# An expert layer's output with tokens on the rows: activations as weights, and the bias as a matmul

## The diff under test

The second layer's operands trade places: 125 tokens' activations are stationary and 128 columns of `w2` stream, so that the tokens are on the output's rows at once. The bias, which now lies along the row, comes by a first matmul of contraction 2: two rows of ones against two rows that hold the high and the low bf16 part of all experts' biases. These parts are made once on VectorE before the rows begin. The turn and its PSUM round trip are gone, and the residual enters with the first expert's weighted output. On ScalarE the Gelu of the output reads 256 columns of 125 partitions and adds no bias.

```diff
-            sp.dma_start(biases[1], b2).then_inc(s_bias, 16)
+            sp.dma_start(biases[1], b2.rearrange("e d -> (e d)").partition_broadcast(2)).then_inc(s_bias, 16)
...
 # ScalarE
-                act.activation(eo[:, k, :], ps_e[k][:, 0:T], ACT.Gelu, bias=b2_sel[:, k, b:b + 1]).then_inc(s_eo, 1)
+                act.activation(eo[0:P, k, :], ps_e[k][0:P, 0:NT * D], ACT.Gelu).then_inc(s_eo, 1)
...
 # VectorE, once
-            dve.tensor_copy(b2_sel[:].rearrange("p k b -> p (k b)"), ps_r[:, 128:128 + TOPK * B]).then_inc(s_rv, 1)
+            dve.tensor_copy(b2_high[:], b2_rows).then_inc(s_b2, 1)
+            dve.tensor_copy(ones_b[:], ones[0:2, 0:P]).then_inc(s_b2, 1)
+            dve.wait_ge(s_b2, 2)
+            dve.tensor_tensor(b2_low[:], b2_rows, b2_high[:], ALU.subtract).then_inc(s_b2, 1)
+            dve.tensor_scalar(b2_one[:], b2_high[:], identf[0:2, 0:1], None, ALU.mult).then_inc(s_b2, 1)
+            dve.wait_ge(s_b2, 4)
+            dve.scalar_tensor_tensor(b2_two[:], b2_low[:], identf[0:2, 1:2], b2_one[:], ALU.mult, ALU.add).then_inc(s_b2, 1)
...
 # VectorE, each row
-                    dve.tensor_scalar(y0[:], eo[:, 0, :], weight_bc[:, 0, b:b + 1], None, ALU.mult).then_inc(s_y, 1)
+                    dve.scalar_tensor_tensor(y0[0:P, :], eo[0:P, 0, :], weight, h_ring[0:P, b % H_RING, :],
+                                             ALU.mult, ALU.add).then_inc(s_y, 1)
                     return
...
-                dve.scalar_tensor_tensor(y[:], eo[:, 1, :], weight_bc[:, 1, b:b + 1], y0[:], ALU.mult,
-                                         ALU.add).then_inc(s_y, 1)
-            def finish(b):
...
-                dve.tensor_tensor(out_sb[0:P, :], ps_y[0:P, 0:NT * D], h_ring[0:P, b % H_RING, :], ALU.add).then_inc(s_o, 1)
+                dve.scalar_tensor_tensor(out_sb[0:P, :], eo[0:P, 1, :], weight, y0[0:P, :], ALU.mult,
+                                         ALU.add).then_inc(s_o, 1)
...
 # TensorE, each row and expert
-                for c in range(HC):
-                    for n, (wp, part) in enumerate(((0, hid_h), (0, hid_l), (1, hid_h))):
-                        last = pe.matmul(ps_e[k][:, 0:T], ws[:, e, wp, HID + c * D:HID + (c + 1) * D], part[:, k, c, :],
-                                         start=(c == 0 and n == 0), stop=(c == HC - 1 and n == 2))
+                for t in range(NT):
+                    dst = ps_e[k][0:P, t * D:(t + 1) * D]
+                    pe.matmul(dst, ones_b[:], b2_two[:, bass.ds(e * D, D)], start=True, stop=False)
+                    for c in range(HC):
+                        for n, (wp, part) in enumerate(((0, hid_h), (0, hid_l), (1, hid_h))):
+                            last = pe.matmul(dst, part[:, k, c, t * P:(t + 1) * P],
+                                             ws[:, e, wp, HID + c * D:HID + (c + 1) * D],
+                                             start=False, stop=(c == HC - 1 and n == 2))
                 last.then_inc(s_e, 1)
-            def finish(b):
-                pe.wait_ge(s_y, b * 2 + 2)
...
-                for t in range(NT):
-                    last = pe.transpose(ps_y[0:P, t * D:(t + 1) * D], y[:, t * P:(t + 1) * P], identf[:])
-                last.then_inc(s_yt, 1)
```

More of the change, by code:

```diff
@@ L835, in experts_phase @@
         ones, iota = fills
-        b1f, b2f = biases
+        b1f, b2_rows = biases
         h_ring = sb("h_ring", [D, H_RING, NT * D])
@@ L853, in experts_phase @@
         b1_sel = sb("b1_sel", [D, HC, TOPK, B])
-        b2_sel = sb("b2_sel", [D, TOPK, B])
         hid = sb("hid", [D, TOPK, HC, T])
@@ L861, in experts_phase @@
         hid_l = sb("hid_l", [D, TOPK, HC, T], BF16)
-        eo = sb("eo", [D, TOPK, T])
-        y0 = sb("y0", [D, T])
-        y = sb("y", [D, T])
+        eo = sb("eo", [D, TOPK, NT * D])
+        y0 = sb("y0", [D, NT * D])
         out_sb = sb("out_sb", [D, NT * D])
+        ones_b = sb("ones_b", [2, P], BF16)
+        b2_high, b2_low = sb("b2_high", [2, E * D], BF16), sb("b2_low", [2, E * D], BF16)
+        b2_one, b2_two = sb("b2_one", [2, E * D], BF16), sb("b2_two", [2, E * D], BF16)
         s_hrow = [sem(f"h_row_back{i}") for i in range(H_RING)]
+        s_b2 = sem("output_bias_parts")
         s_zero, s_oh = sem("zero_made"), sem("choice_spread")
@@ L871, in experts_phase @@
         s_h, s_hid, s_hh, s_hl = sem("hidden"), sem("hidden_gelu"), sem("hidden_hi"), sem("hidden_lo")
-        s_e, s_eo, s_y, s_yt, s_o, s_w_out = (sem(n) for n in (
-            "expert_out", "expert_gelu", "weighted", "weighted_turned", "out_ready", "out_written"))
+        s_e, s_eo, s_y, s_o, s_w_out = (sem(n) for n in (
+            "expert_out", "expert_gelu", "weighted", "out_ready", "out_written"))
         block = ctx.enter_context(nc.Block())
@@ L919, in output @@
                 act.wait_ge(s_e, s + 1)
-                if b > 0:
-                    act.wait_ge(s_y, s - 1)
-                act.activation(eo[:, k, :], ps_e[k][:, 0:T], ACT.Gelu, bias=b2_sel[:, k, b:b + 1]).then_inc(s_eo, 1)
-            act.wait_ge(s_rv, 18)
+                if b > 0 and k == 0:
+                    act.wait_ge(s_y, b)
+                elif b > 0:
+                    act.wait_ge(s_o, b)
+                act.activation(eo[0:P, k, :], ps_e[k][0:P, 0:NT * D], ACT.Gelu).then_inc(s_eo, 1)
+            act.wait_ge(s_rv, 17)
             run_rows(hidden, output)
@@ L990, in output @@
                 dve.wait_ge(s_eo, s + 1)
+                weight = weight_bc[0:P, k, b:b + 1]
                 if k == 0:
+                    dve.wait_ge(s_hrow[b % H_RING], 16 * (b // H_RING + 1))
                     if b > 0:
-                        dve.wait_ge(s_y, s)
-                    dve.tensor_scalar(y0[:], eo[:, 0, :], weight_bc[:, 0, b:b + 1], None, ALU.mult).then_inc(s_y, 1)
+                        dve.wait_ge(s_o, b)
+                    dve.scalar_tensor_tensor(y0[0:P, :], eo[0:P, 0, :], weight, h_ring[0:P, b % H_RING, :],
+                                             ALU.mult, ALU.add).then_inc(s_y, 1)
                     return
-                dve.wait_ge(s_y, s)
-                if b > 0:
-                    dve.wait_ge(s_yt, b)
-                dve.scalar_tensor_tensor(y[:], eo[:, 1, :], weight_bc[:, 1, b:b + 1], y0[:], ALU.mult,
-                                         ALU.add).then_inc(s_y, 1)
-            def finish(b):
-                dve.wait_ge(s_yt, b + 1)
-                dve.wait_ge(s_hrow[b % H_RING], 16 * (b // H_RING + 1))
+                dve.wait_ge(s_y, b + 1)
                 if b > 0:
                     dve.wait_ge(s_w_out, 16 * b)
-                dve.tensor_tensor(out_sb[0:P, :], ps_y[0:P, 0:NT * D], h_ring[0:P, b % H_RING, :], ALU.add).then_inc(s_o, 1)
-            run_rows(hidden, output, finish)
+                dve.scalar_tensor_tensor(out_sb[0:P, :], eo[0:P, 1, :], weight, y0[0:P, :], ALU.mult,
+                                         ALU.add).then_inc(s_o, 1)
+            run_rows(hidden, output)
         @block.tensor
@@ L1034, in _ @@
             for c in range(HC):
-                pe.matmul(ps_y[:, c * TOPK * B:(c + 1) * TOPK * B], b1f[:, c * D:(c + 1) * D], onehot_t[:],
-                          start=True, stop=True)
-            pe.matmul(ps_r[:, 128:128 + TOPK * B], b2f[:], onehot_t[:], start=True, stop=True).then_inc(s_r, 1)
+                last = pe.matmul(ps_y[:, c * TOPK * B:(c + 1) * TOPK * B], b1f[:, c * D:(c + 1) * D], onehot_t[:],
+                                 start=True, stop=True)
+            last.then_inc(s_r, 1)
             pe.wait_ge(s_idx, 16)
@@ L1061, in output @@
                     pe.wait_ge(s_eo, s - 1)
-                for c in range(HC):
-                    for n, (wp, part) in enumerate(((0, hid_h), (0, hid_l), (1, hid_h))):
-                        last = pe.matmul(ps_e[k][:, 0:T], ws[:, e, wp, HID + c * D:HID + (c + 1) * D], part[:, k, c, :],
-                                         start=(c == 0 and n == 0), stop=(c == HC - 1 and n == 2))
-                last.then_inc(s_e, 1)
-            def finish(b):
-                pe.wait_ge(s_y, b * 2 + 2)
-                if b > 0:
-                    pe.wait_ge(s_o, b)
-                for t in range(NT):
-                    last = pe.transpose(ps_y[0:P, t * D:(t + 1) * D], y[:, t * P:(t + 1) * P], identf[:])
-                last.then_inc(s_yt, 1)
+                if b == 0 and k == 0:
+                    pe.wait_ge(s_b2, 5)
+                for t in range(NT):
[6 more added lines that the diff above has]
+                                             start=False, stop=(c == HC - 1 and n == 2))
+                last.then_inc(s_e, 1)
             e = [*load_choices(0), *load_choices(2)]
@@ L1080, in choices_ahead, with run_rows @@
                     e.extend(load_choices(b + 4))
-            run_rows(lambda b, k, s: hidden(b, k, s, e[s]), lambda b, k, s: output(b, k, s, e[s]), finish, choices_ahead)
-def run_rows(hidden, output, finish=None, ahead=None):
```

(10 more changed lines are left out.)

## The computation

```python
for k in range(2):                            # the two chosen experts
    e = chosen[b, k]
    hidden = gelu(h_norm[b] @ w1[e] + b1[e])  # (250, 128) @ (128, 512)
    eo = gelu(hidden @ w2[e] + b2[e])         # (250, 512) @ (512, 128)
    out[b] += weight[b, k] * eo               # out[b] starts as h[b], the residual
```

## Where the time went without the edit

| what | before |
|---|---|
| median of 3 runs | 1139.57 us (1139.33 to 1139.57) |
| the profiled execution, its span | 1139.23 us, 1137.4 us |
| TensorE busy, whole span | 1074.7 us (94%) |
| TensorE, VectorE, ScalarE busy, 800 to 1120 us | 320.00, 275.01, 233.87 us of 320.00 |
| granted TensorE clock, 800 to 1120 us | 1.00 |
| second layer's matmuls, 128 x 250, high and low part | 270 and 268 ns each from issue to end |
| weight loads: 128 x 128, and with 125 columns (attention) | 96 to 98 ns, and 137 ns |

### Its profile

How to read it: one execution, slowest core, us unless ns; L and a number is a source line. 1 busy time by engine, 2 the same in 40 slices (tenths; PEclk the granted TensorE clock), 3 DMA queues, 4 the chain that set the end, 5 groups by cost and what they waited for, 6 DMA issues and landing times. The chain is left out here.

```text
span 1137.4 us, 31156 instructions
## 1 busy us (share of the span) xinstructions
PE 1074.7 (94%) x10460; PEld 885.7 (78%) x10460; DVE 938.3 (82%) x2414; ACT 811.5 (71%) x1995; POOL 251.6 (22%) x465
## 2 busy tenths in 40 slices
PE   2799999999999999999999999968999999999997
PEld 1577787777777877877877877737888888888886
DVE  4678888888888888898888888736888888888887
ACT  4377777777777777777777777735777777777775
POOL 2234243334324233333324324100000000000000
PEclk9899999999999999999999999978999999999999
DMA  2222332322322332322232232110111111111111
GB/s 56 78 79 70 93 82 68 100 70 79 86 77 73 91 85 68 97 71 74 81 88 83 70 93 71 52 33 10 48 49 49 50 47 47 47 48 48 50 50 38
DMA packets 89382, 75.38 MB, mean 66 GB/s; under 512 B 42880, under 2 KB 81928, under 8 KB 89232
## 3 DMA queue, kind: packets, MB, share of 16 engines
q1 hardware_dynamic: 89232, 73.39, 23.2%
HBM read 40.08 MB, written 32.77 MB: 64 GB/s over the span
## 5 line engine op out<-in xcount | busy, mean ns | idle before, releaser
L542 DVE TENSOR_REDUCE mx<-ps_s 125x2 f32<-125x500 f32 x512 | 345.4, 676 | 90.3 <-PE ps_s L696 86.0
L427 ACT ACTIVATE pt<-ps_st 125x500 f32<-125x500 f32 x512 | 302.3, 592 | 29.0 <-PE ps_st L718 29.0
L914 ACT ACTIVATE hid<-ps_h,b_sel 128x250 f32<-128x250 f32 x512 | 198.1, 470 | 60.2 <-PE ps_h L1054 59.6
L716 PE MATMUL ps_st<-stacks 100*125 100x250 bf16 x1024 | 233.0, 280 | 5.3 <-ACT pt L427 0.3
L696 PE MATMUL ps_s<-stacks 96*125 96x250 bf16 x1024 | 196.4, 274 | 5.4 <-DVE mx L542 3.4
L718 PE MATMUL ps_st<-diag,identb 125*125 125x125 bf16 x1024 | 197.7, 219 | 0.0
L1054 PE MATMUL ps_h<-xt_all,ws 128*128 128x250 bf16 x1536 | 186.6, 271 | 0.0
L1064 PE MATMUL ps_e<-hid_h,ws 128*128 128x250 bf16 x1024 | 185.2, 270 | 0.4 <-DVE hid_l L987 0.4
L1054 PEld LDWEIGHTS ps_h<-xt_all,ws 128*128 x1536 | 149.8, 98 | 15.9 <-issue 0.2
L716 PEld LDWEIGHTS ps_st<-stacks 100*125 100x125 bf16 x1024 | 139.8, 137 | 27.6 <-ACT pt L427 20.9
L987 DVE TENSOR_TENSOR hid_l<-hid,hid_h 128x1000 bf16<-128x1000 f32 x128 | 153.7, 1201 | 4.4
(11 more groups left out here) (136 smaller groups left out, 1621.2 us busy)
## 6 DMA issues: line engine op xcount, KB each, us to landing
scratch<-parts SPq DMA_DIRECT2D x64, 250.0 KB, 3.2
stacks<-scratch SPq DMA_DIRECT2D x128, 125.0 KB, 2.7
stacks<-scratch SPq DMA_DIRECT2D x128, 62.5 KB, 2.8
h_rows<-h_all SPq DMA_DIRECT2D x64, 125.0 KB
h_ring<-h_rows SPq DMA_DIRECT2D x64, 125.0 KB
out_h<-out_sb SPq DMA_DIRECT2D x64, 125.0 KB
wf<-in_w SPq DMA_DIRECT2D x16, 256.0 KB, 3.8
x_raw<-in_x SPq DMA_DIRECT2D x16, 125.0 KB, 3.0
```

The costliest lines, as they stand in the source:

```text
L427: act.activation(pt[0:P, h, :, :].rearrange("p a t -> p (a t)"), ps_st[h % 2][0:P, 0:NT * T], ACT.Exp, scale=LAMBDA).then_inc(s_exp, 1)
L542: dve.tensor_reduce(mx[0:P, h * NT:(h + 1) * NT], ps_s[h % 2][0:P, 0:NT * T].rearrange("p (a t) -> p a t", a=NT), AX_X, ALU.max).then_inc( ...
L716: pe.matmul(dst, head(1, row, h, ROWS_ALL, t * P, P), head(0, row, h, ROWS_ALL, 0, T), start=True, stop=True)
L914: last = act.activation(hid[:, k, c, :], ps_h[2 * k + half][:, j * T:(j + 1) * T], ACT.Gelu, bias=b1_sel[:, c, k, b:b + 1])
```

## Timing with the edit

New time over old: 1.0645, so slower.

The changed kernel takes 1213.28 us (1212.81 to 1213.90), where the one before, beside it, takes 1139.57 us: a ratio of 1.0645 with a 95% interval of 1.0627 to 1.0664, or 74 us more.

What follows compares the result with a forecast made beforehand. TensorE was taken to bound the experts' stage; second layer +4.5 us, start about +1 and end about -1.4 summed to +4 us, hence 1143 us, range 1134 to 1164, with a 0.53 chance of slower.

Steps and rivals of the forecast that it cites:

- the right engine: Experts' stage: TensorE sets the pace, its matmuls without gaps, while VectorE and ScalarE find idle time in every row.
- The price of 58 ns: Second layer: a short matmul of 128 columns costs 58 ns, its weight load hidden, judged from attention-stage matmuls.
- The step that failed: Second layer: all 52 matmuls, 4 for the bias included, priced at 58 ns, 3.02 us a row.
- The risk stated on the slow side: Second layer: a short matmul with a register-chosen address takes 65 ns to issue, giving about 1165 us.
- the predicted row: Experts' stage: a row of 5.53 us whose second layer costs 3.02 instead of 2.95 us, +4.5 us over 64 rows.
- The way to the other side: Second layer: short matmuls follow every 55.5 ns, the layer costs 2.89 us, the time is about 1135 us.
- The start and the end: Bias parts made on VectorE before the first rounding, about +1 us; last turn lost at the end, about -1.4 us.
- the -1.4 us for the end: End of the kernel: the last turn is lost, about -1.4 us.
- VectorE's work for a row: Experts' stage: VectorE gets lighter by about 0.3 us a row, which buys nothing, since it wasn't the limit.

## Afterwards

### Why the prediction was wrong

The main cause, outright: the bias matmul contracts 2 rows and stands between matmuls that contract 128, and each such visit stalls TensorE for 0.28 us beyond the matmul's own 58 ns. There are four visits a row, 1.13 us, and over the 63 intervals between rows that is 71 of the 74 us lost. With the contraction padded to 128 rows of mostly zeros, and the rest of TensorE's work unchanged, the kernel took 1146.75 us instead of 1213.28.

- The prediction (1143 us, range 1134 to 1164) named the right engine: TensorE sets the pace, and the other engines wait. That held, with TensorE busy for 380.00 of 380.00 us between 800 and 1180 us.
- The price of 58 ns for a second-layer matmul of 128 columns with its load of 125 columns held: ten steps in 0.58 us.
- The step that failed was to price the four bias matmuls like these, 52 x 0.058 = 3.02 us a row for the second layer. The 48 others did cost 58 ns; the four bias matmuls cost 0.34 us each, so the second layer took 48 x 0.058 + 4 x 0.34 = 4.14 us. The bias term was read as a matter of columns alone. The rows it rested on had contractions of 100, 125, 96 and 128 rows, all above 64, and so couldn't show what 2 rows do.
- The risk stated on the slow side, that each short matmul with a register-chosen address takes 65 ns, named the wrong mechanism, and its 1165 us fell 48 us short. The 48 matmuls of that kind kept 58 ns, and with the bias at a fixed address the kernel took 1212.79 us.
- Where the contraction was 128 rows, the predicted row (24 x 0.107 + 3.02 = 5.59 us) came out: 5.58 us against 5.52 before, +0.06 x 63 = 4 us. The time was 8 us above the kernel before instead of 4, because about every fourth expert's share of a row came late, 4.4 us in all, in a way that no term had. Such rows appear only once the stream of short matmuls has no stalls, and their late matmuls start within 2.7 us of the end of a register read by TensorE's queue; the cause stays open.
- The way to the other side, a short matmul every 55.5 ns and 1135 us, did not come: the pace was 58 ns. A time near that one was measured only with the four bias matmuls left out, 1134.39 us, 0.9961 of the kernel before, and for another reason: 48 short matmuls a row instead of 52. The bias is what turns a small gain into a loss.
- The start and the end were small, as said, though the -1.4 us for the end rested on no row. The first cast of VectorE came 6.75 us after its copy of the router's weights instead of 6.35, +0.4 us where +1 was expected. VectorE's work for a row fell by 0.28 us as forecast, but by one step of three and not by both steps around the turn: the residual now enters with the first expert's output, and the weighted sum stays. The end gained 0.8 us instead of 1.4: from the last cast to the end of the span 8.7 us instead of 9.5, since the last row's result, once it no longer waits for the turn, waits 2.24 us for the store of the row before it, which frees the tile:

```profile
1204.72 0.48 DVE L1007 SCALAR_TENSOR_TENSOR y<-eo,weight_bc,h_ring 125x256 f32<-125x256 f32 x1
1207.44 0.48 DVE L1013 SCALAR_TENSOR_TENSOR out_sb<-eo,weight_bc,y 125x256 f32<-125x256 f32 x1 [2.24 <-DMA out_h<-out_sb]
```

The trace of the kernel before held a hint elsewhere. Where the experts' stage begins, matmuls that contract 8 rows are followed by ones that contract 128:

```profile
774.98 0.63 PE L1037 MATMUL ps_r<-onehot_t,b2f 8*128 8x128 f32 x2
775.54 4.46 PEld L1054 LDWEIGHTS ps_h<-xt_all,ws 128*128 x31 [0.23 <-issue]
775.54 4.63 PE L1054 MATMUL ps_h<-xt_all,ws 128*128 128x250 bf16 x30
```

The load of the first 128-row matmul waits 0.23 us for nothing that the profile shows and begins together with its matmul, as the loads around the 2-row matmul do in the changed kernel. It happens once there, so it is a hint and no price.

Where the line runs, between a contraction that costs nothing extra and one that stalls, was measured too. With 64 rows in the bias matmul the kernel took 1214.71 us, with 65 rows 1149.25 us. And the cost is one for each visit: with the two bias matmuls of an expert next to each other (two visits a row) it took 1177.81 us, halfway. The Trainium skill, "TensorEngine Tiling (Array Packing)", section "Key Properties", says that a change of the tiling mode drains TensorE, and its section "Available Configurations" lists the full height of 128 rows, then 64 and 32. These runs agree with it if a contraction of at most 64 rows is issued in a divided mode: 0.28 us for each visit at 2 and at 64 rows, nothing at 65. The profile doesn't name the mode, so that reading is an inference from the step between 64 and 65.

The Trainium skill, "TensorE: Matmul & The Clock Gate", section "Why this matters for your kernels", says that a single matmul of 32 rows takes the time of one of 128. No run here has 32 rows. The nearest that this case shows agrees in part: the second of two adjacent 2-row matmuls added 0.05 us. For a lone 2-row matmul between 128-row ones the measurement decides otherwise: it cost the stream 0.34 us against 0.058.

### What to carry to other kernels

Price a matmul by its neighbours as well as by its columns: in a stream of full-height matmuls, one with a contraction of 2 or of 64 rows cost 0.28 us extra for each visit here, at 128 columns. A small contraction for a bias, a mask or a rank-one term is worth padding with zeros above 64 rows (with 65 and 128 rows it cost 58 ns) or putting in one run with others of its kind (two adjacent ones paid once). The padding did not make this change a gain: with it the kernel took 1146.75 us, against 1138.82 for the kernel before beside it. When a trace is to supply a price, look whether its rows have the new instruction's height, width and neighbours, and treat a term for which there is no such row as unpriced.

### What the runs showed of the hardware

- One row of contraction, 64 to 65, was worth 65 us over 64 rows with four visits each: 1214.71 against 1149.25 us. The height itself cost nothing within either side: 2 and 64 rows gave rows of 6.70 and 6.71 us, 65 and 128 gave 5.59 and 5.58.
- The stall is spread over three steps, 0.15 us before the 2-row matmul, 0.20 after it and 0.10 after the first 128-row one, where each is 0.058 otherwise. The weight loads of the 2-row matmul and of the one behind it begin with their matmuls (902.79, 902.98 us), where they otherwise begin about 0.06 us ahead. The profile names only part of it, "issue" before the first of an expert's two visits (23.5 us over 114 times); around the second TensorE counts as busy throughout.
- A read of four numbers into registers by TensorE's queue (the experts of two rows) took a median of 332 ns where the short matmuls stalled or all matmuls were longer, and 725, 732 and 912 ns in the three kernels whose short matmuls ran without stalls (bias of 65 rows, of 128 rows, none).
